# A tile's query and key chain in the slot ahead of its old one, on one core of a Trainium2 chip

## The chip, the cores and the metric

One core of a Trainium2 chip runs the whole program in one launch. TensorE (PE) multiplies matrices, VectorE (DVE) reduces and normalises, ScalarE (ACT) evaluates functions and copies from PSUM, GpSimd (POOL) takes element-wise work, SyncE (SP) issues most DMAs. The metric is the device time of one execution in microseconds; lower is better.

## The reference

The input x is 32 sequences of 64 tokens with 256 channels, ctx_2048 has the same shape. Four residual blocks follow one another:

```python
x = x + L0_xattn(layernorm(x), mask, ctx_2048, ctx_2048, wq, wk, wv, wo)
x = x + L0_ffn(layernorm(x), w_gate, w_up, w_down)          # quantised weights and activations
x = x + L1_xattn(layernorm(x), ctx_2048, Wq, bq, Wk, bk, Wv, bv, Wo, bo)
x = x + L1_ffn(layernorm(x), gamma, beta, bases, slopes, output_scale)
```

The change concerns the third block (and the fourth, which runs beside it). The third takes x and ctx as images of 64 channels by 256 positions, eight heads of eight channels:

```python
q, k, v = split_heads(Wq x + bq), split_heads(Wk c + bk), split_heads(Wv c + bv)
q, k = apply_rotary(q_emb, q), apply_rotary(k_emb, k)
p = softmax(q k^T / sqrt(8));  out = Wo (p v) + bo
```

The fourth normalises again, picks one of 64 tiles of four channels for each token by signs of the normalised row, and evaluates a spline of 16 pieces there, between the least and the greatest value of the tile's tokens.

## The kernel before

The 2048 tokens are NT = 16 tiles of 128 (two sequences each). Blocks one and two run first, in a software pipeline of eight units of two tiles. Blocks three and four then run in 16 slots; slot s works on several tiles at once, and each engine has its own list, written out by hand, which it follows in order. Engines wait for one another by semaphores that count up.

In slot s before the change:
- *Front, tile s+2 (the query and key chain).* DVE takes the statistics of tile s+3 (norm_bn, norm_aggr, norm_var, ln3), POOL the power and the shift (rstd L384, shift3 L416), ACT applies them (ln3_apply L643), PE projects (proj_q L1000, proj_k L1009). ACT takes the projection out of PSUM (rope_out L652). POOL multiplies by cosine and sine and adds (split steps 0 and 1: L401, L402, L405). The sum is split into three bfloat16 parts: ACT casts (cast L662), POOL subtracts (split steps 2 and 3: L408, L411). SP stores the parts to DRAM (L337) and reads them back in another layout (the reload, L346): QS and KS, three buffers of each, tile t in buffer t % 3. This is `spread`: store Q, wait, reload Q, store K, wait, reload K; the reload of Q, and what is behind it in SP's list, also waits for the scores of the tile that had the buffer.
- *Maxima, tile s+1.* PE multiplies queries by keys (score_max L1036, eight groups m), DVE reduces each to row maxima (reduce_max L1473, 1024 columns).
- *Scores, tiles s-1 and s.* The maxima are turned (max_turn L1047), negated and copied (max_out L674) and placed by SP as an extra row of QS (max_rows L353). PE then computes scores with the maxima subtracted (score L1060), ACT exponentiates (exp L693, named soft in the slot's list). Score groups 4 to 7 of tile s-1 come first, as steps 0 to 3, then groups 0 to 3 of tile s.
- *Values, tile s-1* (values L1077, named weighted in the list; av_out L680), *output, tile s-2*: av_turn L1088, den_inverse L1480, normalize L1486, o_turn L1096, o_out L686, out_proj L1108, residual L1491, ln4 and ln5 (ln4_apply L1498, statistics L1447, L1455, L1461), *routing, tiles s-3 and s-4*: ln5_apply L1509, scale5 L429, shift5 L435, signs L439, route_sign L668, tiles L1515, sums L1520, cluster L1525, key L1532, best L1537, onehot L1541, route_mask L422, slice L1546, add4 L443.

Scores and maxima share a ring of three PSUM buffers, two banks each, in the fixed order score step 0, maxima 0, score step 1, maxima 1 and so on (`score_buf`, `buf_free`): each takes the buffer used three places earlier in that order. So maxima k waits for the exponential of score step k-1, and score step k for the reduce of maxima k-2. The projections, the turned maxima and the output projection take turns in one further bank, MISC.

Ahead of slot 0, tiles 0 and 1 run the chain together with the last units; tile 0's maxima follow, then proj_q(2); the rest of tile 2's chain is in slot 0.

Of the kernel before, what the change touches and what calls it, by code (L numbers as in the profile page):

```python
# [64 lines left out]
parts_stored vz_ready  # L65
# [14 lines left out]
def decoder_kernel(nc, A, out):  # L80
    with ExitStack() as ctx:
# [213 lines left out]
        def _(sp):  # L295
# [33 lines left out]
            def spread(t, u, w):  # L329

                sv = scr[u].rearrange("(a r) (par c g) t -> a par c r (g t)", a=2, par=2, c=HC)
                for a in range(2):
                    n = t * 2 + a
                    sp.wait_ge(sem["parts_ready"], n + 1)
                    for at, m, piece in ((0, 3, 0), (3, 2, 1), (5, 1, 2)):
                        src = (parts[:, a, piece:piece + 1, :].to_broadcast([P, m, D]) if a else parts[:, a, 0:m, :])
                        sp.dma_start(scr[u][6 * a + at:6 * a + at + m].rearrange("r p t -> p r t"),  # L337
                                     src).then_inc(sem["parts_stored"], 16)
                    if a == 0:
                        if not (isinstance(t, int) and t < NBUF):  # L340

                            sp.wait_ge(sem["sT_psum"], (t - (NBUF - 1)) * GRANULES)
                    sp.wait_ge(sem["parts_stored"], (n + 1) * (16 * STORES))
# [32 lines left out]
        def _(pool):  # L376
# [82 lines left out]
            for t in range(2):  # L459
# [8 lines left out]
            rstd("ln3", ve3[:, :], rs3[:, :], 2)  # L468
            shift3(2)

            def slot(s):
                if live(s - 3):
                    add4(s - 3)
                if live(s + 2):
                    split(s + 2, 0, 0)
                    split(s + 2, 0, 1)
                    split(s + 2, 0, 2)
                if live(s + 3):
                    rstd("ln3", ve3[:, :], rs3[:, :], s + 3)
                if live(s + 2):  # L480
                    split(s + 2, 0, 3)
                if live(s + 3):
                    shift3(s + 3)
                if live(s + 2):
                    split(s + 2, 1, 0)
                    split(s + 2, 1, 1)
                if live(s - 4):
                    route_mask(s - 4)
                if live(s + 2):
                    split(s + 2, 1, 2)  # L490
                if live(s - 3):
                    scale5(s - 3)
                if live(s + 2):
                    split(s + 2, 1, 3)
                if live(s - 3):
                    shift5(s - 3)
                    signs(s - 3)
                if live(s - 2):
                    rstd("ln4", ve4[:, 0:1], rs4[:, 0:1], s - 2)
                    rstd("ln5", ve4[:, 1:2], rs4[:, 1:2], s - 2)  # L500
# [54 lines left out]
        def _(act):  # L555
# [100 lines left out]
            def cast(t, a, i):  # L656
# [3 lines left out]
                if i == 0 and not (isinstance(t, int) and t == 0):  # L660
                    act.wait_ge(sem["parts_stored"], (n - 1) * (16 * STORES))
# [80 lines left out]
            unit(UNITS + 1, 1)  # L742
            ln3_apply(2)

            def slot(turn, off):
                s = tile(turn, off)[0]
                here = s if isinstance(s, int) else (turn, off)
                last, this, front = live(s - 1), live(s), live(s + 2)
# [19 lines left out]
                if live(s - 2):
                    o_out(s - 2)
                soft(1)  # L770
                if live(s + 3):
                    ln3_apply(s + 3)
                soft(2)
                if front:
                    cast(s + 2, 1, 0)
                soft(3)
                if front:
                    cast(s + 2, 1, 1)
                soft(4)
                soft(5)  # L780
                soft(6)
                if live(s - 3):
                    route_sign(s - 3)
# [47 lines left out]
        def _(pe):  # L831
# [159 lines left out]
            def proj_q(t):  # L991
# [5 lines left out]
                if not isinstance(t, int) or t > 0:  # L997
                    pe.wait_ge(sem["vz_ready"], t)
# [13 lines left out]
            def proj_v(t, u, w):  # L1012
                pe.wait_ge(sem["rope_k"], t + 1)
                if not isinstance(t, int) or t > 3:
# [84 lines left out]
            def out_proj(t):  # L1099

                if live(t + 4):
                    pe.wait_ge(sem["rope_k"], t + 5)
# [55 lines left out]

            for m in range(MAXG):
                score_max(*tile(0, 0), m, -1)  # L1160
            proj_q(2)


            def slot(turn, off):
# [19 lines left out]

                if live(s - 2):
                    av_turn(s - 2)
                scores(0)
                if this:
                    max_turn(s)
                if live(s + 2):  # L1190
# [737 lines left out]
```

## Time and profile before

| what | us |
|---|---|
| runs, median of 3 (lowest to highest) | 584.3 (582.69 to 591.28) |
| profiled execution, its own time | 581.97 |
| its span | 579.9 |
| PE, DVE, ACT, POOL busy | 439.2, 438.3, 311.6, 220.6 |

The span runs from the first to the last recorded instruction of the profiled execution; the execution's own time has 2.1 us more around it. Busy time is the union of an engine's instruction intervals. PE's granted clock is given in shares of full speed. The first 250 us are blocks one and two, the slots run from about 252 to 530, and the last 50 are the end of block four and the stores.

### The profile page before, as it was taken

What the parts mean: (1) busy time and instruction counts of PE and PEld (TensorE: products, weight loads), DVE (VectorE), ACT (ScalarE), POOL (GpSimd) and SP (SyncE); (2) the same over time, 40 slices, a digit from 0 to 9 for tenths busy, and PEclk for the clock granted to TensorE, in tenths of its full rate; (3) what the DMA queues carried; (4) which work ended last, traced back from release to release, by engine and by line L of the source; (5) the groups of instructions that cost most, each with busy time, mean ns of one, the idle gap of its engine ahead of it and who ended that gap; (6) DMA issues with size and microseconds to landing.
All of it is one profiled execution on the core that took longest, in us unless ns stands there. A gap on an engine that the chain in (4) does not pass through costs nothing.

```text
span 579.9 us, 10305 instructions
## 1 busy us (share of the span) xinstructions
PE 439.2 (76%) x3546; PEld 270.4 (47%) x3546; DVE 438.3 (76%) x1027; ACT 311.6 (54%) x551; POOL 220.6 (38%) x343
## 2 busy tenths in 40 slices
PE   3788896989899866554898898788887988878120
PEld 2566674767667634322444444344443443334020
DVE  3567789677877664574568899799998998855886
ACT  1222543453454425322678888688887786556214
POOL 3100000000000014234436778777777576364510
PEclk9776999899999979765589999899999998779655
DMA  8931010101101000222333334333344233000004
GB/s 269 288 129 36 2 37 1 36 3 33 36 0 37 27 2 27 81 83 65 92 111 109 115 112 114 105 98 107 115 121 119 87 110 99 21 2 1 1 0 145
DMA packets 48217, 43.15 MB, mean 74 GB/s; under 512 B 4333, under 2 KB 44461, under 8 KB 48045
## 3 DMA queue, kind: packets, MB, share of 16 engines
q1 hardware_dynamic: 39213, 36.29, 21.2%
q10 hardware_dynamic: 8960, 6.29, 3.9%
q8 instruction: 25, 0.41, 0.3%
q14 instruction: 19, 0.16, 0.1%
HBM read 27.73 MB, written 14.68 MB: 73 GB/s over the span
## 4 chain that ended last, share of the span: by engine, by line
PE 45%; DVE 15%; issue 11%; ACT 11%; POOL 8%; DMA 7%; SPq 2%; POOLq 1%; DVEq 0%; ACTq 0%
PE bank L1077 8%; PE big L942 8%; DVE lookf L1473 5%; DMA scr<-parts 3%; DMA KS<-scr 3%; PE twin L909 3%; PE twin L898 3%; PE big L1060 3%; PE twin L850 2%; PE big L1036 2%; PE twin L857 2%; PE bank L867 2%; ACT wattn L652 2%; POOL wattn L405 1%; POOL wattn L401 1%
## 5 line engine op out<-in xcount | busy, mean ns | idle before, releaser
L384 POOL TENSOR_TENSOR rs<-ve,halfneg 128x1 f32<-128x1 f32 (+1 forms) x64 | 37.9, 593 | 232.7 <-DVE ve L1285 187.9
L1473 DVE TENSOR_REDUCE lookf<-big 128x4 bf16<-128x1024 f32 x85 | 102.0, 1217 | 25.8 <-PE big L1036 25.3
L693 ACT ACTIVATE PB<-big 128x1024 f32<-128x1024 f32 x86 | 87.2, 1021 | 15.6 <-PE big L1060 15.2
L1077 PE MATMUL bank<-PB,VZ 128*32 128x256 f32 x1024 | 71.3, 411 | 0.1
L1473 DVE TENSOR_REDUCE lookf<-twin 128x4 bf16<-128x1024 f32 x43 | 52.4, 1218 | 8.2 <-PE twin L1036 7.9
L942 PE MATMUL big<-PB,xhT 128*128 128x416 f32 x128 | 50.9, 543 | 0.0
L693 ACT ACTIVATE PB<-twin 128x1024 f32<-128x1024 f32 x42 | 42.9, 1021 | 9.5 <-PE twin L1060 9.5
L615 ACT ACTIVATE outf<-big,aGh 128x832 f32<-128x832 f32 x16 | 15.3, 954 | 56.3 <-PE big L942 51.5
L1077 PEld LDWEIGHTS bank<-PB,VZ 128*32 128x32 f32 x1024 | 29.7, 115 | 28.5 <-issue 15.4
L401 POOL TENSOR_TENSOR wattn<-wattn,cos 128x256 f32<-128x256 f32 x32 | 23.6, 737 | 49.0 <-ACT wattn L652 49.0
L1036 PE MATMUL big<-KS,QS 48*128 48x256 bf16 x340 | 36.2, 303 | 6.2 <-DMA KS<-scr 3.5
L1060 PE MATMUL big<-QS,KS 49*128 49x256 bf16 x344 | 36.1, 292 | 4.8 <-DVE lookf L1473 4.3
L662 ACT CAST parts<-wattn 128x256 bf16<-128x256 f32 x64 | 25.8, 404 | 22.4 <-POOL wattn L405 12.2
L942 PEld LDWEIGHTS big<-PB,xhT 128*128 128x128 f32 x128 | 26.0, 204 | 18.8 <-issue 17.6
L1371 DVE SCALAR_TENSOR_TENSOR outf<-outf 128x832 f32<-128x832 f32 x16 | 16.4, 1025 | 21.7 <-ACT outf L617 21.6
L408 POOL TENSOR_TENSOR wattn<-wattn,parts 128x256 f32<-128x256 f32 x32 | 21.6, 673 | 22.4 <-ACT parts L662 22.4
L652 ACT ACTIVATE wattn<-bank,bias 128x256 f32<-128x256 f32 x60 | 25.2, 471 | 7.2 <-PE bank L1000 4.0
L942 PE MATMUL big<-wgT,xqT 128*128 128x416 bf16 x64 | 15.2, 364 | 13.3 <-DVE outf L1374 13.3
L411 POOL TENSOR_TENSOR parts<-wattn,parts 128x256 bf16<-128x256 f32 x32 | 21.4, 669 | 9.5 <-ACT parts L662 9.4
L1060 PEld LDWEIGHTS big<-QS,KS 49*128 49x128 bf16 x344 | 10.5, 96 | 30.9 <-DVE lookf L1473 15.4
L405 POOL TENSOR_TENSOR wattn<-wattn 128x256 f32<-128x256 f32 x32 | 23.3, 728 | 2.5
L1036 PEld LDWEIGHTS big<-KS,QS 48*128 48x128 bf16 x340 | 15.3, 103 | 18.8 <-DMA KS<-scr 4.5
(214 smaller groups left out, 1013.1 us busy)
## 6 DMA issues: line engine op xcount, KB each, us to landing
scr<-parts SPq DMA_DIRECT2D x32, 192.0 KB, 2.2
QS<-scr SPq DMA_DIRECT2D x32, 192.0 KB
KS<-scr SPq DMA_DIRECT2D x32, 192.0 KB
scr<-parts SPq DMA_DIRECT2D x32, 128.0 KB, 2.3
kT<-in_ctxT ACTq DMA_DIRECT2D x16, 128.0 KB, 2.4
vb<-in_ctx ACTq DMA_DIRECT2D x16, 128.0 KB, 2.7
PB<-in_slopes_row SPq DMA_DIRECT2D x1, 2048.0 KB, 8.5
cst<-in_ctx ACTq DMA_DIRECT2D x16, 128.0 KB, 2.1
```

Source lines behind the costliest of these rows:

```text
L384: nc.gpsimd.tensor_tensor(rs, ve, halfneg[:, 0:w], ALU.pow).then_inc(sem[name + "_rstd"], 1)
L401: nc.gpsimd.tensor_tensor(rope[:, a, 0, :], rope[:, a, 0, :], cos[:, :], ALU.mult)
L405: nc.gpsimd.tensor_tensor(qk[:, a, :], rope[:, a, 0, :], rope[:, a, 1, :], ALU.add).then_inc(sem["qk_sum"], 1)
L408: nc.gpsimd.tensor_tensor(qkr[:, a, :], qk[:, a, :], parts[:, a, 0, :], ALU.subtract).then_inc(sem["rest1"], 1)
L652: last = nc.scalar.activation(rope[:, a, i, :], proj_bank(t)[:, i * D:(i + 1) * D], ACT.Identity, bias=bias[:, 2 * a + i:2 * a + i + 1])
L662: nc.scalar.copy(parts[:, a, i, :], (qkr if i else qk)[:, a, :]).then_inc(sem["part2" if i else "part1"], 1)
L693: nc.scalar.activation(PB[:, k, :], buf.rearrange("p s n -> p (s n)"), ACT.Exp, scale=float(HC) ** -0.5).then_inc(sem["exp_ready"], 1)
L942: last = mm(dst[:, f, :], src[:, c, j * P:(j + 1) * P], w[:, c, f * FH:(f + 1) * FH], start=c == 0, stop=c == DC - 1)
L1036: last = mm(buf[:, par, i * D:(i + 1) * D], QS[u][r:r + 48, b, pair, tt * P:(tt + 1) * P], KS[u][r:r + 48, b, pair, :], start=True, stop=True)
L1060: last = mm(buf[:, par, st * D:(st + 1) * D], KS[u][r:r + 49, b, pair, st * P:(st + 1) * P], QS[u][r:r + 49, b, pair, :], start=True, stop ...
L1077: last = mm(AV[32 * g:32 * g + 32, half * D:(half + 1) * D], VZ[u][:, st * 4 + g, at:at + 32], PB[:, 4 * half + g, par * 512 + st * D:par ...
L1473: V.tensor_reduce(col, buf.rearrange("p a (i n) -> p a i n", i=2), AX, ALU.max).then_inc(sem["max_ready"], 1)
```

## The change

The front moves one slot ahead: in slot s the chain now works on tile s+3 instead of s+2 (statistics on s+4), from the normalisation to the store of the parts. The reload stays where it was, tile s+2 in slot s. So `spread` is cut into `store` and `spread`. The store count, one semaphore before, is now one for each half. Tile 2's whole chain stands ahead of slot 0, with proj_q(2) in front of tile 0's maxima, proj_k(2) behind the third of them, and proj_q(3) behind the eighth. The values' projection (proj_v, v_out) stays with tile s+2. Every engine's list in the slot gets a new order, and the waits that hand MISC on follow it. No operation is added or removed.

```diff
@@ SP
+            def store(t, u, w):
+                for a in range(2):
+                    sp.wait_ge(sem["parts_ready"], t * 2 + a + 1)
+                    for at, m, piece in ((0, 3, 0), (3, 2, 1), (5, 1, 2)):
...
+                        sp.dma_start(scr[u][6 * a + at:6 * a + at + m].rearrange("r p t -> p r t"),
+                                     src).then_inc(sem[f"parts_stored{a}"], 16)
+            def spread(t, u, w):
...
+                if t >= NBUF:
+                    sp.wait_ge(sem["sT_psum"], (t - (NBUF - 1)) * GRANULES)
+                for a in range(2):
+                    sp.wait_ge(sem[f"parts_stored{a}"], (t + 1) * (16 * STORES))
                     for par in range(2):
...
-            spread(*tile(0, 0))
-            spread(*tile(0, 1))
+            for t in range(NBUF):
+                store(*tile(0, t))
+                spread(*tile(0, t))
             def slot(turn, off):
                 if live(tile(turn, off)[0]):
                     max_rows(*tile(turn, off))
-                if live(tile(turn, off + 2)[0]):
+                if NBUF <= tile(turn, off + 2)[0] < NT:
                     spread(*tile(turn, off + 2))
+                if live(tile(turn, off + 3)[0]):
+                    store(*tile(turn, off + 3))
@@ POOL: slot(s), the new order (conditions left out)
+ add4(s-3); split(s+3,0,0); split(s+3,0,1); route_mask(s-4); scale5(s-3); shift5(s-3)
+ rstd("ln3", s+4); split(s+3,0,2); shift3(s+4); signs(s-3); split(s+3,1,0); split(s+3,1,1)
+ rstd("ln4", s-2); split(s+3,0,3); split(s+3,1,2); split(s+3,1,3); rstd("ln5", s-2)
@@ ACT: slot(s), the new order
+ rope_out(s+3,0); soft(0); max_out(s); soft(1); soft(2); o_out(s-2); rope_out(s+3,1); cast(s+3,0,0)
+ soft(3); cast(s+3,0,1); ln3_apply(s+4); load_ctx(s+4); route_sign(s-3); soft(4); soft(5)
+ cast(s+3,1,0); soft(6); cast(s+3,1,1); v_out(s+2); soft(7); av_out(s-1)
@@ PE
             def proj_q(t):
-                    pe.wait_ge(sem["vz_ready"], t)
+                    pe.wait_ge(sem["vz_ready"], min(t, 2) if t < 4 else t - 1)
+                if t == 3:
+                    pe.wait_ge(sem["rope_k"], 3)
             def proj_k(t, u, w):
-                if not isinstance(t, int) or t >= 2:
-                    pe.wait_ge(sem["maxT_ready"], t - 1)
+                if t >= 3:
+                    pe.wait_ge(sem["maxT_ready"], t - 2)
             def max_turn(t):
-                if live(t + 2):
-                    pe.wait_ge(sem["rope_q"], t + 3)
+                if live(t + 3):
+                    pe.wait_ge(sem["rope_q"], t + 4)
+            proj_q(2)
             for m in range(MAXG):
                 score_max(*tile(0, 0), m, -1)
-            proj_q(2)
+                if m == 2:
+                    proj_k(*tile(0, 2))
+            proj_q(3)
@@ PE: slot(s), the new order
+ maxima(0); scores(0); av_turn(s-2); max_turn(s); scores(1); scores(2); maxima(1); proj_k(s+3); o_turn(s-2)
+ maxima(2); maxima(3); scores(3); weighted(0,2); out_proj(s-2); weighted(2,2); maxima(4); scores(4); scores(5)
+ proj_v(s+2); weighted(4,2); scores(6); maxima(5); maxima(6); weighted(6,2); maxima(7); scores(7); proj_q(s+4)
@@ DVE
+            norm_stats("ln3", 2)
             for m in range(MAXG):
                 reduce_max(0, m, score_buf(-1, m, 1))
-            norm_stats("ln3", 2)
+                if m == 3:
+                    norm_stats("ln3", 3)
@@ DVE: slot(s), the new order
+ key(s-4); maxima(0); best(s-4); bn ln3(s+4); den_inverse(s-2); onehot(s-4); normalize(s-2); aggr ln3(s+4)
+ ln5_apply(s-3); maxima(1); var ln3(s+4); maxima(2); maxima(3); residual(s-2); slice(s-4); bn ln4(s-2)
+ tiles(s-3); aggr ln4(s-2); sums(s-3); var ln4(s-2); maxima(4); ln4_apply(s-2); cluster(s-3); bn ln5(s-2)
+ maxima(5); aggr ln5(s-2); maxima(6); var ln5(s-2); maxima(7)
```

In the slots' lists the order is written as one line for several calls; the lists before are in the functions printed above.

## Rows read from the trace of the kernel before

**Rows 1.** The page's parts 1 and 2: busy time by engine; granted clock in 40 slices.

```profile
PE 439.2 (76%) x3546; PEld 270.4 (47%) x3546; DVE 438.3 (76%) x1027; ACT 311.6 (54%) x551; POOL 220.6 (38%) x343
...
PEclk9776999899999979765589999899999998779655
```

**Rows 2.** Windows view, one slot a row; columns: length, each engine's busy time, clock, DMA.

```profile
268.60:284.90 16.30, 12.16 (x66) 6.20 (x66) 10.08 (x12) 8.41 (x16) 7.69 (x13) 0.50 0.34 99
284.90:302.40 17.50, 15.85 (x146) 7.81 (x146) 10.00 (x10) 12.65 (x21) 7.74 (x13) 0.73 0.34 99
348.10:363.30 15.20, 13.25 (x150) 6.97 (x150) 14.79 (x33) 12.93 (x22) 12.10 (x20) 1.00 0.38 107
363.30:381.60 18.30, 15.10 (x150) 7.32 (x150) 14.88 (x33) 12.99 (x22) 12.17 (x20) 0.91 0.35 104
```

**Rows 3.** Timeline around a slow slot: start, length, engine, line, operation; then wait and releaser.

```profile
357.75 1.51 SPq L337 DMA_DIRECT2D scr<-parts  x3
...
362.61 1.36 SPq L346 DMA_DIRECT2D KS<-scr  x2
...
367.68 0.39 PE L1036 MATMUL big<-KS,QS 48*128 48x256 bf16 x4 [1.61 <-DMA KS<-scr]
...
368.11 1.23 DVE L1473 TENSOR_REDUCE lookf<-big 128x4 bf16<-128x1024 f32 x1 [1.69 <-PE big L1036]
```

**Rows 4.** The page's costliest groups: busy time, mean ns of one, then idle time before.

```profile
L693 ACT ACTIVATE PB<-big 128x1024 f32<-128x1024 f32 x86 | 87.2, 1021 | 15.6 <-PE big L1060 15.2
...
L401 POOL TENSOR_TENSOR wattn<-wattn,cos 128x256 f32<-128x256 f32 x32 | 23.6, 737 | 49.0 <-ACT wattn L652 49.0
...
L662 ACT CAST parts<-wattn 128x256 bf16<-128x256 f32 x64 | 25.8, 404 | 22.4 <-POOL wattn L405 12.2
...
L408 POOL TENSOR_TENSOR wattn<-wattn,parts 128x256 f32<-128x256 f32 x32 | 21.6, 673 | 22.4 <-ACT parts L662 22.4
...
L652 ACT ACTIVATE wattn<-bank,bias 128x256 f32<-128x256 f32 x60 | 25.2, 471 | 7.2 <-PE bank L1000 4.0
```

**Rows 5.** Timeline of DVE in a fast slot.

```profile
357.53 0.42 DVE L1447 BATCH_NORM_STATS2 st<-xall 128x6 f32<-128x256 f32 x1
...
358.02 0.06 DVE L1454 MEMSET hold<- 128x1 f32 x1
...
361.73 1.21 DVE L1473 TENSOR_REDUCE lookf<-big 128x4 bf16<-128x1024 f32 x1
...
362.86 0.41 DVE L1515 TENSOR_REDUCE tsc<-wk 128x64 f32<-128x256 f32 x1
```

**Rows 6.** Timeline of DVE: two instructions of L1509, one of L1498.

```profile
318.28 0.41 DVE L1509 TENSOR_SCALAR kT<-kT,mv,rs 128x256 f32<-128x256 f32 x1
...
350.43 0.64 DVE L1509 TENSOR_SCALAR kT<-kT,mv,rs 128x256 f32<-128x256 f32 x1
...
359.41 0.41 DVE L1498 TENSOR_SCALAR kT<-xall,mv,rs 128x256 f32<-128x256 f32 x1
```

**Rows 7.** Timeline of POOL, ACT and DVE at the start; the last row is slot 14's.

```profile
252.55 0.72 POOL L401 TENSOR_TENSOR wattn<-wattn,cos 128x256 f32<-128x256 f32 x1
...
256.45 0.67 POOL L411 TENSOR_TENSOR parts<-wattn,parts 128x256 bf16<-128x256 f32 x1 [0.52 <-ACT parts L662]
...
263.52 0.56 POOL L384 TENSOR_TENSOR rs<-ve,halfneg 128x1 f32<-128x1 f32 x1 [6.40 <-DVE ve L1461]
...
267.24 0.84 ACT L652 ACTIVATE wattn<-bank,bias 128x256 f32<-128x256 f32 x2 [2.17 <-PE bank L1000]
...
271.73 1.22 DVE L1473 TENSOR_REDUCE lookf<-big 128x4 bf16<-128x1024 f32 x1 [6.79 <-PE big L1036]
...
288.42 2.35 DVE L1473 TENSOR_REDUCE lookf<-big 128x4 bf16<-128x1024 f32 x2 [4.25 <-PE big L1036]
...
304.75 1.23 DVE L1473 TENSOR_REDUCE lookf<-twin 128x4 bf16<-128x1024 f32 x1 [1.64 <-PE twin L1036]
...
497.12 1.23 DVE L1473 TENSOR_REDUCE lookf<-twin 128x4 bf16<-128x1024 f32 x1 [0.77 <-PE twin L1036]
```

More of the change, by code:

```diff
@@ L457, in _ @@
             unit(UNITS)
-            for t in range(2):
+            for t in range(3):
                 rstd("ln3", ve3[:, :], rs3[:, :], t)
@@ L466, in _ @@
             pool.wait_ge(sem["sig_ready"], 1)
-            rstd("ln3", ve3[:, :], rs3[:, :], 2)
-            shift3(2)
+            rstd("ln3", ve3[:, :], rs3[:, :], 3)
+            shift3(3)
             def slot(s):
@@ L742, in _ @@
             unit(UNITS + 1, 1)
+            load_ctx(*tile(0, 3))
             ln3_apply(2)
+            rope_out(2, 0)
+            cast(2, 0, 0)
+            rope_out(2, 1)
+            cast(2, 0, 1)
+            cast(2, 1, 0)
+            cast(2, 1, 1)
+            ln3_apply(3)
             def slot(turn, off):
@@ L1012, in proj_v @@
             def proj_v(t, u, w):
[L1013 to L1014 removed]
+                pe.wait_ge(sem["rope_k"], min(t + (2 if t > 1 else 1), NT))
+                if t > 3:
                     pe.wait_ge(sem["x3_ready"], t - 3)
@@ L1640, in maxima @@
                         reduce_max(s + 1, m, score_buf(here, m, 1))
+                if done:
+                    route_key(s - 4)
+                maxima(0)
+                if done:
+                    route_best(s - 4)
                 if ahead:
-                    norm_bn("ln3", s + 3)
+                    norm_bn("ln3", s + 4)
                 if back:
                     den_inverse(s - 2)
-                if ahead:
-                    norm_aggr("ln3", s + 3)
+                if done:
+                    route_onehot(s - 4)
                 if back:
@@ L1650, in slot @@
                 if ahead:
[L1651 to L1654 removed]
+                    norm_aggr("ln3", s + 4)
                 if route:
                     ln5_apply(s - 3)
[L1657 to L1659 removed]
+                maxima(1)
+                if ahead:
+                    norm_var("ln3", s + 4)
+                maxima(2)
+                maxima(3)
                 if back:
                     residual(s - 2)
[L1662 to L1665 removed]
+                if done:
+                    route_slice(s - 4)
                 if back:
@@ L1668, in slot @@
                     norm_bn("ln4", s - 2)
+                if route:
+                    route_tiles(s - 3)
+                if back:
                     norm_aggr("ln4", s - 2)
+                if route:
+                    route_sums(s - 3)
+                if back:
                     norm_var("ln4", s - 2)
+                maxima(4)
+                if back:
+                    ln4_apply(s - 2)
+                if route:
+                    route_cluster(s - 3)
+                if back:
+                    ln5_bn(s - 2)
                 maxima(5)
                 if back:
-                    ln4_apply(s - 2)
-                    ln5_bn(s - 2)
                     norm_aggr("ln5", s - 2)
+                maxima(6)
+                if back:
                     norm_var("ln5", s - 2)
-                maxima(6)
                 maxima(7)
-                if route:
-                    route_tiles(s - 3)
-                if done:
-                    route_slice(s - 4)
-                if route:
-                    route_sums(s - 3)
-                    route_cluster(s - 3)
             for s in range(NT):
```

146 lines of the change are left out of this document (64 added, 82 removed).

## The prediction

> **What bounds the kernel now.** The page's busy times and its 40 slices come first. PE and DVE are both busy 76% of the span, an average over an earlier stage that the change leaves alone and the sixteen slots that it rewrites; PE's clock falls in the stretch where the two meet [rows 1]. So I read slot by slot, from the evacuation of one tile's turned maxima (L674) to the next, with the windows view. A fast slot is 15.20 us and DVE is busy 14.79 of it: DVE bounds it, with 0.41 idle; PE, ACT and POOL have 1.95, 2.27 and 3.10 to spare [rows 2]. From 302.4 to 493.7 there are twelve slots: nine of 15.2 to 15.5, two of 18.30 (one is shown), one of 17.5. A slow slot has no more work than a fast one (DVE 14.88 against 14.79), so its 3.1 us is waiting.
>
> The timeline of that slow slot names the wait. The key parts' store is issued at 357.75, the reload of KS only at 362.61, and the maxima matmuls that need it run at 367.68, released by that reload; DVE stands 1.69 us for them [rows 3]. PE's granted clock falls to 0.91 of full speed over the slot (1.00 in the fast one), so some matmuls ran at the lower of its two levels, 1.2 GHz, and the rest of the 3.1 us is lost there [rows 2]. From the first to the last of the twelve "first maximum of a slot" rows, 304.75 to 497.12, the mean slot is 192.37 / 12 = 16.03 us [rows 7].
>
> The first two slots are different: the clock is 0.50 and 0.73, DVE has only about 10 us of work each, and it stands 6.79 us before tile 1's maxima and 4.25 before tile 2's [rows 2, 7].
>
> **The change, part by part.**
>
> *The reload.* After the change a tile's parts are stored one slot ahead, and the reload waits only for the eighth score group of the tile whose buffers it takes. That group now stands fourth among the scores; ACT reaches its exponential after two rope_outs (0.84 each: two ops of about 0.42), three exponentials of 1.02, max_out and o_out (taken as casts) and a cast of 0.40 [rows 4], so PE issues it about 5 us into the slot. Four reload DMAs follow; from issue of KS to the matmul that it freed took 5.07 us with its landing [rows 3], Q's pair ahead adds about 1.4. So KS lands by 11.5 and its reader, maxima(0) of the next slot, comes at about 14.6: 3 us of cover. Without that cover the old price returns: 3.1, 3.1 and 2.3 in the three long slots.
>
> *SP's queue.* Order in a slot: max_rows(s), spread(s+2), store(s+3). Behind the store's wait for POOL's third key part stand the next slot's max_rows and reload. POOL's list up to that part is rstd, add4 and the two halves of the chain with routing between; at 0.73 for a product and 0.67 for a difference it ends near 12.4 of the slot, the store issue (1.5, [rows 3]) near 14, and the maxima to be placed exist only 2 us into the next slot. The store lands by about 17, the reload wants it at 14.6 + 5 = 19.6. Both hidden, by 2.6 us.
>
> *DVE's order.* The same instructions, but pairs that wait for each other now have something between them. bn_stats (0.42) to its aggregate is 0.49 start to start, while a reduce of 1.21 is followed by an independent one after 1.13: 0.08 before its end [rows 5]. A dependent pair thus costs at most 0.15 more than two independent ones, at least 0. Seven adjacent pairs are split (key/best, sums/cluster, ln4 bn/aggr and aggr/var, ln4_apply/ln5 bn, ln5 bn/aggr and aggr/var); at 0.10, since four are short, 0.7 a slot. 15.20 - 0.7 = 14.5 with today's idle, 14.1 without it.
>
> *New waits on DVE.* Two are close. tiles(s-3) needs POOL's list down to signs, then ACT's sign. POOL starts at 0.9, when rope_out is done: three ops of split(0) 2.2 and the mask 0.7 (as a product) to 3.8, scale5 and shift5 1.5, rstd 0.56, a difference 0.67, shift3 (one column, taken as half an rstd) 0.3, signs 0.73: 7.5; the sign, taken as one op of rope_out, ends at 8.0 [rows 4, 7]. DVE arrives after four maxima (4 x 1.13) and twelve smaller ops. The 25 smaller ones share 14.79 - 8 x 1.21 = 5.1, 0.2 each; the twelve hold the longest, I give them 3.4: 7.9. ln4_apply needs rstd ln4, which stands behind split(1,0) and split(1,1): 7.5 + 2.2 + 0.56 = 10.3; DVE arrives four small ops and a maximum later, at 9.8. Together 0.1 to 0.7; I take 0.4 in place of most of today's 0.41. Slot: 14.6 (floor 14.1, ceiling 15.2 if the waits eat all the split pairs give).
>
> The row of ln5_apply is lengthened from 0.41 to 0.64 when POOL is at work beside it, ln4_apply stays 0.41 [rows 6]. The Trainium skill, page "SBUF — State Buffer", section "Who interferes with whom", says that a tensor_scalar in a two-port mode and a GpSimd instruction lock each other out entirely; the trace agrees that there is a loss, but with 0.23 less than a whole POOL instruction. By that rule ln4_apply, now beside POOL's splits, could wait a whole one of 0.74; by the row I leave it at 0.
>
> *Tile 2's chain ahead of slot 0.* proj_q(2) now stands on PE ahead of tile 0's maxima, so those wait for it. POOL is still on tile 1's keys until 256.45 + 0.67 = 257.12. From rstd to rope_out took 267.24 - 263.52 = 3.72, so rope_out(2) is at 260.9, done 261.7. One half of the chain with its casts took 257.12 - 252.55 = 4.57 [rows 7]; two take 9.1: 270.9. rstd(3) to proj_q(3)'s end is 3.72 again: 274.6, and the first maxima of tile 1 at 275.0 instead of 271.73: 3.3 lost. Tile 0's maxima and the norm between them (8 x 1.14 + 0.8 from 261.2) end at 271.2, inside that. Given back in slot 0: maxima(0) follows proj_q at once, no longer behind max_turn and proj_k, which is DVE's 4.25 wait. Slot 0 was 288.42 - 271.73 = 16.7; 16.7 - 4.25 = 12.4: tile 2 at 287.4, up to 289 if score groups now stand between the maxima, against 288.42 [rows 7]. Slot 1 loses its 1.64 wait ahead of 304.75 too, but PE is busy 15.85 of 17.50 there at the low clock [rows 2], so I allow it 1. Tile 3 then at 303 to 306 against 304.75. I take 0.5 gained; bounds 3 gained, 4 lost.
>
> *The end.* Slots 13 to 15 have no chain left to run; slot 14 may shorten, the last ones wait for score and value matmuls as before. I take 0, with 2 either way.
>
> **Sum.** 581.97 (the profiled run's own time; its span is 579.9, 2.1 lie around it; the median is 584.3, 2.3 higher). Twelve slots: 12 x 14.6 = 175.2 against 192.37, a gain of 17.2. Start 0.5. 581.97 - 17.7 = 564.3, said as 564.
>
> **Rivals.**
> - *The moved waits take the split pairs' gain (0.18).* Slot 15.2 throughout, only the slow slots go: 192.37 - 182.4 = 10: 572. For it: both chains above end within 0.6 of DVE's arrival. Against: POOL has 3.1 us spare.
> - *The start is not given back (0.08).* PE, in order, stands for proj_q(2) and the 3.3, and at the low clock slots 0 and 1 stay 16.5 long: 564 + 0.5 + 3.3 + 4 = 572.
> - *DVE and POOL hold each other up (0.07).* ln4_apply grows by the 0.23 that ln5_apply shows, to 0.74 at worst: 12 x 0.23 = 2.8, 12 x 0.74 = 8.9: 567 to 573. The rule of "SBUF — State Buffer" above would make it the upper end.
> - *The change does not do what it says (0.05).* The reload stays late, because its wait for the scores comes at 8 rather than 5 us; the three long slots stay long: 564 + 8.5 = 572.5.
> - *Slower (0.07).* POOL finishes the key parts after the next slot has begun. Then max_rows(s+1) stands behind store(s+3) on SP and scores(4) waits. It decides when the third key part comes later than about 17.5 of a slot instead of 12.4; each us beyond adds one a slot. With slots of 17.1: 582 + 12 x 1.07 = 595.
>
> **How the numbers follow.** The forecast has 0.55: 564, by itself 556 (slot 14.1, start 3 better) to 570. The rivals lie at 567 to 574, the slower one at 595. Leaving out the slower one, the range is 556 to 577: the 573 of the worst of the others and the start's 4. A measurement here tells about 2% from no change, 11.7 us, so 572.6 is the border to the median. Faster by over 2%: 0.55, the port case, and half of the two at 572: 0.72. Within 2%: 0.20. Slower: 0.08.
>
> **What would show it.** Right: no KS reload as releaser of maxima matmuls in the slots after the second; windows of 14.3 to 15 with clock 1.00 throughout and DVE still at 14 or more; first maxima of tile 1 near 275, of tile 3 near 304. Wrong: DVE idle before L1498 or L1515 above 0.7 a slot, with POOL or ACT as releaser; L1498 longer than 0.41; a clock below 1.00 from the fourth slot on; matmuls L1060 waiting for a DMA.

## The result, and the profile after

The changed kernel takes 563.52 us (median of 4 runs, 558.94 to 567.72) against 584.88 for the kernel before (4 runs beside it): a ratio of 0.959, 95% interval 0.948 to 0.970. The ratio is of the means and leaves out the slowest run of the changed kernel, which lies over 1.5% above its fastest. The profiled execution took 562.45, with a span of 560.6 against 579.9.

First the page of the changed kernel, parts 1, 2 and 4 (busy time by engine, the clock granted in 40 slices, the chain that ended last by engine), to be read beside [rows 1]:

```profile
PE 433.2 (77%) x3546; PEld 272.4 (49%) x3546; DVE 434.4 (77%) x1027; ACT 307.9 (55%) x551; POOL 221.4 (39%) x343
...
PEclk9777978799999997985658999999999999989555
...
DVE 39%; PE 32%; issue 11%; ACT 9%; POOL 6%; DMA 2%; POOLq 1%; SPq 0%; DVEq 0%; ACTq 0%
```

PE's busy time fell by 6.0 and DVE's by 3.9, far less than the 19.3 us of span: most of what went was waiting. In the clock's row the steady slots have 9 throughout, where the row before has an 8 in the middle and 8, 7, 7 towards the end; DVE now makes 39% of the chain that ended last and DMA 2% (15% and 7% on the page before). Then the windows view, with the columns of [rows 2]: the changed kernel's first slot and two of its steady slots.

```profile
279.54:293.63 14.09, 12.76 (x72) 6.09 (x72) 10.37 (x14) 8.89 (x16) 8.14 (x14) 0.50 0.34 100
...
349.61:364.31 14.70, 13.35 (x150) 7.03 (x150) 14.70 (x33) 12.81 (x24) 12.19 (x21) 1.00 0.39 118
364.31:379.02 14.71, 13.35 (x150) 7.02 (x150) 14.71 (x33) 12.81 (x23) 12.21 (x21) 1.00 0.40 120
```

There is no long slot any more: the eight from 334.90 to 452.55 are all 14.7, at the higher of the two clocks throughout (1.00), and DVE has no idle time in them. The timeline of the slot from 364.31 (start, length, engine, line, operation) shows what fills it:

```profile
365.10 0.72 POOL L409 TENSOR_TENSOR wattn<-wattn 128x256 f32<-128x256 f32 x1
365.26 0.62 DVE L1559 TENSOR_SCALAR vb<-key,kmax 128x64 f32<-128x64 f32 x1
...
368.37 1.37 SPq L347 DMA_DIRECT2D QS<-scr  x2
...
369.78 0.64 SPq L347 DMA_DIRECT2D KS<-scr  x1
...
372.58 0.55 POOL L388 TENSOR_TENSOR rs<-ve,halfneg 128x1 f32<-128x1 f32 x1
373.10 0.67 POOL L415 TENSOR_TENSOR parts<-wattn,parts 128x256 bf16<-128x256 f32 x1
373.17 0.75 DVE L1516 TENSOR_SCALAR kT<-xall,mv,rs 128x256 f32<-128x256 f32 x1
...
373.80 3.74 SPq L335 DMA_DIRECT2D scr<-parts  x6
...
377.18 0.39 PE L1049 MATMUL big<-KS,QS 48*128 48x256 bf16 x4
377.38 0.73 POOL L447 TENSOR_TENSOR xall<-xall,kT 128x256 f32<-128x256 f32 x1
...
377.84 0.35 DVE L1550 SCALAR_TENSOR_TENSOR key<-tsc,key 128x64 f32<-128x64 f32 x1
```

Two things are to be seen. KS's reload leaves SP at 369.78, 7.4 us ahead of its reader at 377.18, and ahead of the store; in [rows 3] it left 5.07 ahead, and the reader waited for it. And three of DVE's instructions are long: ln4_apply (L1516) 0.75, onehot (L1559) 0.62 and key (L1550) 0.35, against 0.41, 0.24 and 0.22 in the kernel before. Each started while a POOL instruction ran, and ended 0.05 to 0.15 after that instruction's end (373.77, 365.82, 378.11). In the kernel before, ln4_apply is in [rows 6] and onehot (L1541 there) is this row:

```profile
350.99 0.24 DVE L1541 TENSOR_SCALAR vb<-key,kmax 128x64 f32<-128x64 f32 x1
```

The last view is the timeline of the start, to be read beside [rows 7]: the end of the earlier stage in the kernel before (its first line), then in the changed kernel the same instruction, proj_q(3), the first maxima of tiles 1, 2 and 3, and slot 14's.

```profile
252.14 0.48 DVE L1400 SCALAR_TENSOR_TENSOR xall<-bank,bD,xall 128x256 f32<-128x256 f32 x1 [3.42 <-PE bank L971]
...
255.65 0.48 DVE L1418 SCALAR_TENSOR_TENSOR xall<-bank,bD,xall 128x256 f32<-128x256 f32 x1 [3.42 <-PE bank L982]
...
276.04 2.07 PE L1013 MATMUL bank<-xn,wqb 128*128 128x256 f32 x4 [3.87 <-ACT xn L647]
...
278.69 1.22 DVE L1491 TENSOR_REDUCE lookf<-big 128x4 bf16<-128x1024 f32 x1 [3.79 <-PE big L1049]
...
292.29 1.22 DVE L1491 TENSOR_REDUCE lookf<-big 128x4 bf16<-128x1024 f32 x1 [0.99 <-PE big L1049]
...
306.61 1.23 DVE L1491 TENSOR_REDUCE lookf<-twin 128x4 bf16<-128x1024 f32 x1 [0.29 <-PE twin L1049]
...
479.31 1.21 DVE L1491 TENSOR_REDUCE lookf<-twin 128x4 bf16<-128x1024 f32 x1
```

The earlier stage, which the change leaves alone, began its last such instruction at 252.14 in the profile before and at 255.65 here. Over the thirteen profiles of this study it lies between 251.73 and 256.91, so the 3.51 lie within this scatter. With one profile of the kernel before, an effect of the change on this stage can be neither shown nor excluded; the start is read from that instruction on: to the first maxima of tile 1 19.6 before and 23.0 now, of tile 2 36.3 and 36.6, of tile 3 52.6 and 51.0. The span's 19.3 are then: 3.5 lost in the earlier stage, 1.6 gained up to tile 3, 192.37 - 172.70 = 19.7 in the twelve slots, 82.8 - 81.3 = 1.5 at the end.

### The profile page after: what moved, and what is told of

It is laid out like the page before. It is cut to its first block, busy times and chain, and to the rows that moved or that the text cites. A ratio compares the mean times of both kernels' runs of the same rounds, so it can differ in the third digit from the quotient of the medians.

```text
span 560.6 us, 10304 instructions
## 1 busy us (share of the span) xinstructions
PE 433.2 (77%) x3546; PEld 272.4 (49%) x3546; DVE 434.4 (77%) x1027; ACT 307.9 (55%) x551; POOL 221.4 (39%) x343
## 4 chain that ended last, share of the span: by engine, by line
DVE 39%; PE 32%; issue 11%; ACT 9%; POOL 6%; DMA 2%; POOLq 1%; SPq 0%; DVEq 0%; ACTq 0%
DVE lookf L1491 19%; PE big L953 8%; PE twin L861 2%; PE twin L920 2%; PE twin L909 2%; PE twin L868 2%; PE bank L878 2%; DVE st L1465 2%; PE bank L1092 1%; ACT outf L621 1%; ACT outf L619 1%; DVE kT L1516 1%; DVE kT L1527 1%; POOL rs L388 1%; DVE xs L1564 1%
## 5 line engine op out<-in xcount | busy, mean ns | idle before, releaser
L697 ACT ACTIVATE PB<-big 128x1024 f32<-128x1024 f32 x86 | 86.5, 1018 | 19.7 <-PE big L1075 19.5
L1092 PE MATMUL bank<-PB,VZ 128*32 128x256 f32 x1024 | 68.9, 389 | 2.2 <-ACT ob L690 2.2
L619 ACT ACTIVATE outf<-big,aGh 128x832 f32<-128x832 f32 x16 | 15.2, 953 | 57.8 <-PE big L953 53.0
L1075 PE MATMUL big<-QS,KS 49*128 49x256 bf16 x344 | 33.9, 281 | 10.3 <-DVE lookf L1491 9.6
L1092 PEld LDWEIGHTS bank<-PB,VZ 128*32 128x32 f32 x1024 | 27.4, 110 | 28.0 <-issue 12.6
L405 POOL TENSOR_TENSOR wattn<-wattn,cos 128x256 f32<-128x256 f32 x32 | 23.6, 738 | 39.7 <-ACT wattn L656 39.7
L1049 PE MATMUL big<-KS,QS 48*128 48x256 bf16 x340 | 33.8, 290 | 4.1 <-DVE lookf L1491 2.0
L953 PEld LDWEIGHTS big<-PB,xhT 128*128 128x128 f32 x128 | 26.7, 210 | 19.5 <-issue 18.4
L1013 PE MATMUL bank<-xn,wqb 128*128 128x256 f32 x60 | 19.6, 455 | 10.9 <-ACT xn L647 10.7
L415 POOL TENSOR_TENSOR parts<-wattn,parts 128x256 bf16<-128x256 f32 x32 | 21.4, 669 | 10.8 <-ACT parts L666 10.8
L1075 PEld LDWEIGHTS big<-QS,KS 49*128 49x128 bf16 x344 | 13.1, 96 | 25.9 <-DVE lookf L1491 20.8
L1049 PEld LDWEIGHTS big<-KS,QS 48*128 48x128 bf16 x340 | 14.0, 99 | 21.4 <-issue 9.4
```

The source lines that it names most:

```text
L405: nc.gpsimd.tensor_tensor(rope[:, a, 0, :], rope[:, a, 0, :], cos[:, :], ALU.mult)
L415: nc.gpsimd.tensor_tensor(parts[:, a, 2, :], qkr[:, a, :], parts[:, a, 1, :], ALU.subtract).then_inc(sem["parts_ready"], 1)
L697: nc.scalar.activation(PB[:, k, :], buf.rearrange("p s n -> p (s n)"), ACT.Exp, scale=float(HC) ** -0.5).then_inc(sem["exp_ready"], 1)
L953: last = mm(dst[:, f, :], src[:, c, j * P:(j + 1) * P], w[:, c, f * FH:(f + 1) * FH], start=c == 0, stop=c == DC - 1)
L1049: last = mm(buf[:, par, i * D:(i + 1) * D], QS[u][r:r + 48, b, pair, tt * P:(tt + 1) * P], KS[u][r:r + 48, b, pair, :], start=True, stop=True)
L1075: last = mm(buf[:, par, st * D:(st + 1) * D], KS[u][r:r + 49, b, pair, st * P:(st + 1) * P], QS[u][r:r + 49, b, pair, :], start=True, stop ...
```

## The experiments

Two theories stood at the outset. The prediction's: the early reload removes the long slots, and the split pairs shorten all of them. The rival, out of the trace after: DVE and POOL hold each other up, and this took part of the gain. All kernels below are the changed kernel with the edit shown. Slot lengths are means over four steady slots, and over twelve where they scatter (late_reload, reload_plus2). Each ratio is to runs of the kernel before that stood beside it.

| kernel | us, median | ratio to before, 95% | slot, us |
|---|---|---|---|
| changed kernel | 563.5 | 0.959 (0.948 to 0.970) | 14.70 |
| late_reload | 675.0 | 1.151 (1.140 to 1.162) | 23.6 |
| reload_plus2 | 600.5 (one run) | | 17.3 |
| pairs_adjacent | 573.2 | 0.977 (0.969 to 0.985) | 15.36 |
| ln4_clear | 562.5 | 0.957 (0.949 to 0.965) | 14.59 |
| onehot_clear | 565.1 | 0.964 (0.956 to 0.971) | 15.19 |
| ln4_clear_2 | 555.0 | 0.942 (0.935 to 0.949) | 13.96 |
| waits_only | 566.0 | 0.965 (0.959 to 0.971) | 14.85 |
| start_q3 | 560.9 | 0.953 (0.946 to 0.960) | 14.71 |
| start_sp | 559.1 | 0.953 (0.947 to 0.959) | 14.72 |
| both | 554.5 | 0.940 (0.933 to 0.947) | 13.95 |
| both_sp | 552.7 | 0.941 (0.937 to 0.945) | 13.93 |

**The reload.**

```diff
 (SP, slot) max_rows(s)
-spread(s + 2); store(s + 3)
+store(s + 3); spread(s + 2)
```

> SP's order alone is turned round: in each slot the store of tile s+3 is queued ahead of the reload for tile s+2, everything else as in the changed kernel. If the early reload is what removed the long slots, the four reload DMAs now leave SP only after the last of the six store DMAs, about 13.2 us into a slot of 14.7 (373.80 + 3.74 - 364.31), the KS pair 1.4 later, and the first maxima matmul of the next slot waits for them: in the kernel before, 5.07 us passed from the issue of KS to that matmul, so it would run at 19.6 in place of 14.4. Twelve to thirteen slots of 18 to 20 us instead of 14.7, 600 to 630 us in all, KS as releaser of the maxima matmuls, and a granted clock under 1.00. Rival: the long slots had another cause and DVE's order alone removed them: slots stay under 15.2, at most 570 us.

The slots are 22 to 25 us and the clock of one is 0.71: the direction was right, the size too small. The timeline of one slot, its last store issues, the reload, and PE behind it:

```profile
419.95 3.14 SPq L335 DMA_DIRECT2D scr<-parts  x4
...
424.63 1.33 SPq L347 DMA_DIRECT2D KS<-scr  x2
...
430.47 0.61 PE L1049 MATMUL big<-KS,QS 48*128 48x256 bf16 x4 [8.01 <-DMA KS<-scr]
```

From KS's issue to its reader 5.84 passed, not 5.07, and the expectation counted from the slot's border (L678), while the loop runs from reader to reader, 1.8 earlier: 13.2 + 1.8 + 1.4 + 5.8 = 22.2. The slot shown has 24.2 from reader to reader: from the reader before (406.30) to the end of the last store issue 16.8 passed in place of 15.0. At its lower clock PE was busy 16.1 us of the slot in place of 13.4; that this makes the rest was not tested. How much cover the changed kernel has was asked by delaying the reload alone:

```diff
 (SP, spread)
-sp.wait_ge(sem["sT_psum"], (t - (NBUF - 1)) * GRANULES)
+sp.wait_ge(sem["sT_psum"], (t - (NBUF - 1)) * GRANULES + 2)
```

> The reload's wait alone: it waits for two score groups more than it needs, so it leaves SP after scores(5) instead of scores(3). In the changed kernel's slot the first maxima matmul runs at 362.5, KS is issued 369.78, its reader of the next slot stands at 377.18; from issue to reader a KS reload took 5.07 us (before) to 5.84 (with the order of SP turned round), so the cover is 7.40 less 5.07 to 5.84, 1.6 to 2.3 us. scores(5) ends 9.3 us after the slot's first maxima matmul; the QS pair then takes 1.4, and KS to reader 5.1 to 5.8: slots of 16.1 to 16.8 us if the reload decides from that point on, 580 to 590 us in all, with KS as releaser in every slot. Rival: the cover is larger than that (landing is faster when no other transfer runs): slots stay 14.7.

```profile
402.62 1.33 SPq L347 DMA_DIRECT2D KS<-scr  x2
...
408.36 0.39 PE L1049 MATMUL twin<-KS,QS 48*128 48x256 bf16 x4 [1.16 <-DMA KS<-scr]
```

This timeline shows the reload and its reader, 5.74 apart, waiting for it. The slots are 16.1 to 18.5, 17.3 in the mean, where 16.1 to 16.8 was expected, and the time is 600.5, not 580 to 590: the reload decides, as was said, but it took longer. In this run 5.7 to 7.2 passed from KS's issue to the reader that waited for it, with the next store issued 1.4 behind that reload (4.0 in the changed kernel); in late_reload, with no store near, 5.4 to 6.2. Of the changed kernel's 7.40 that leaves 0.2 to 2.0: the cover is no more than about two us, and at times next to nothing. In both_sp one steady slot's reader waited 0.67 for a KS that had been issued 7.44 earlier.

**DVE's pairs.**

```diff
 (DVE, slot)
-key, maxima(0), best, ... bn ln4, tiles, aggr ln4, sums, var ln4, maxima(4), ln4_apply, cluster, bn ln5, maxima(5), aggr ln5, maxima(6), var ln5
+maxima(0), key, best, ... tiles, bn ln4, aggr ln4, var ln4, sums, cluster, maxima(4), ln4_apply, bn ln5, aggr ln5, var ln5, maxima(5), maxima(6)
```

> DVE's order alone: the seven pairs that wait for each other stand next to each other again (key/best, ln4 bn/aggr, aggr/var, sums/cluster, ln4_apply/ln5 bn, ln5 bn/aggr, aggr/var); what the other engines do is unchanged. DVE is busy without a gap in the changed kernel's slots of 14.70, so the prediction's price of 0.10 a pair would show in full: slots of 15.4, 12 to 13 of them, 8 to 9 us more, 571 to 573; at the upper bound of 0.15 a pair 15.75 and 577. Rival: the pairs cost nothing, because the next instruction starts before the last one ends either way, and the slot's 0.5 us went with the waits of the old order: 14.7 to 14.8, under 565.

Windows view, one steady slot:

```profile
348.33:363.69 15.36, 13.49 (x152) 6.94 (x154) 15.10 (x33) 12.85 (x23) 12.25 (x21) 1.00 0.38 113
```

0.66 more a slot, although ln4_apply, now beside no POOL instruction, is back at 0.40. Its 0.35 and key's 0.05 less, cluster's 0.13 and onehot's 0.07 more make 0.20 less of lengthening: the seven pairs cost 0.86, or 0.12 each. The steps agree: an independent instruction starts 0.08 before the last one ends, a dependent one 0.03 to 0.04 after. As this kernel keeps the early reload, it is also the reload's part without the split pairs: 573 against 586, with 0.5 of lengthening a slot left in it and no long slot among its steady ones.

**DVE and POOL.** First two edits of POOL's order, each meant to leave POOL still while an instruction of DVE runs.

```diff
 (ln4_clear: POOL, slot)
-add4(s - 3); split(s + 3, 0, 0)
+split(s + 3, 0, 0)
-rstd("ln4", s - 2); split(s + 3, 0, 3)
+rstd("ln4", s - 2); add4(s - 2); split(s + 3, 0, 3)
```

> POOL's order alone: the addition of the normalised tile (add4) moves from the head of the next slot to right behind rstd(ln4). It needs the result of DVE's ln4_apply, so POOL stands still while ln4_apply runs, and its first operation in the next slot waits for ACT, so that DVE's key runs alone too. If DVE's two instructions are lengthened by the POOL operation that runs when they start, ln4_apply goes from 0.75 to 0.41 and key from 0.35 to 0.21, the slot from 14.70 to 14.2 to 14.3, and the time falls by 5 to 6 us, to about 558. Rival: the length has to do with the place in DVE's order (its semaphores, the maxima ahead), not with POOL: 0.75 and 0.35 stay, the slot is 14.7 or longer, for POOL's chain comes 0.7 later.

```diff
 (onehot_clear: POOL, slot)
-split(s + 3, 0, 1); route_mask(s - 4)
+route_mask(s - 4); split(s + 3, 0, 1)
```

> POOL's order alone: the mask product, which waits for DVE's onehot, moves ahead of the addition of the query half (third operation of the slot becomes the fourth). POOL stands still while onehot runs: 0.62 to 0.24, if a POOL operation in progress is what lengthens it. ln5_apply then starts beside the query half's addition (0.72) in place of the mask (0.64) and may lose up to 0.3 of that. Slot 14.70 to 14.3 to 14.6, 1.5 to 5 us less, 558 to 562. Rival, not POOL: 0.62 stays, slot 14.7.

In both the instruction that was aimed at became short, and in neither did the slot follow. Windows view and timeline of ln4_clear:

```profile
363.73:378.33 14.60, 13.27 (x152) 6.86 (x154) 14.02 (x34) 12.49 (x23) 12.08 (x21) 1.00 0.41 121
```

```profile
372.22 0.41 DVE L1514 TENSOR_SCALAR kT<-xall,mv,rs 128x256 f32<-128x256 f32 x1 [0.31 <-POOL rs L388]
...
375.56 1.10 PE L1011 MATMUL bank<-xn,wqb 128*128 128x256 f32 x4 [0.89 <-ACT VZ L638]
...
377.03 1.23 DVE L1489 TENSOR_REDUCE lookf<-big 128x4 bf16<-128x1024 f32 x1 [0.27 <-PE big L1047]
```

DVE's work fell by 0.68, more than the 0.48 expected: ln4_apply is 0.41, key 0.22, and onehot, by the shift of POOL's list, 0.22 too. But DVE now arrives before POOL's rstd(ln4) is done (0.31) and before PE has issued the next maxima (0.27), since proj_q ahead of them waits for ACT's value copy. In onehot_clear the length only moved:

```profile
363.61 0.15 DVE L1560 TENSOR_SCALAR vb<-key,kmax 128x64 f32<-128x64 f32 x1
...
372.08 0.73 POOL L412 TENSOR_TENSOR wattn<-wattn,parts 128x256 f32<-128x256 f32 x1
372.19 0.69 DVE L1544 SCALAR_TENSOR_TENSOR key<-csc,ckey 128x64 f32<-128x64 f32 x1
```

onehot is 0.15, but cluster (L1544) has met a POOL instruction and takes 0.69 in place of 0.21, and ln4_apply waits 0.38 for rstd and is 0.75 as before: a slot of 15.19, and a wrong expectation. The next kernel takes ln4_clear's two new waits away as well, and its counterpart takes them away without moving add4.

```diff
 (ln4_clear_2: ln4_clear, and; waits_only: the changed kernel, and)
 (POOL, slot; in ln4_clear_2 add4(s - 2) then stands behind split(s + 3, 1, 1))
-split(s + 3, 1, 0); split(s + 3, 1, 1); rstd("ln4", s - 2)
+split(s + 3, 1, 0); rstd("ln4", s - 2); split(s + 3, 1, 1)
 (ACT, slot)
-cast(s + 3, 1, 1); v_out(s + 2)
+v_out(s + 2); cast(s + 3, 1, 1)
```

> With add4 behind rstd(ln4) DVE's work fell to 14.02 us a slot, but the slot only to 14.60: DVE stood 0.31 for POOL's rstd(ln4) and 0.27 for the first maxima, which PE reached late because proj_q waited 0.89 for ACT's value copy behind a cast that waited 1.32 for POOL. Here, on top of that, rstd(ln4) goes ahead of the second half of the key product on POOL (0.73 earlier) and the value copy ahead of the last cast on ACT. If those two waits are what holds the slot, it becomes 14.0 to 14.2 and the time falls by 5 to 8 us against the changed kernel, 556 to 559. Rival: ln4_apply now starts beside the key sum (0.73) and is lengthened again, to 0.5 to 0.75, or PE (13.27 busy) or POOL's chain give the next wait: 14.4 to 14.6, 561 to 563.

> The changed kernel with two of the three edits of the best slot so far (rstd(ln4) ahead of the key product's sum on POOL, the value copy ahead of the last cast on ACT), and add4 left where it was. In the changed kernel DVE has no idle time in a slot, so taking away waits can give nothing as long as its instructions stay long: ln4_apply would start beside the key sum (ends about 0.25 after its start) and the third query part beside cluster, so the length moves from ln4_apply (0.75) to cluster (0.21); key stays 0.35 and onehot 0.62. Slot 14.6 to 14.8, 562 to 565 us. Rival: the 0.64 a slot between 14.60 and 13.96 came from these two edits and add4 adds nothing: 14.0 to 14.2, 556 us.

Windows view of ln4_clear_2, then the timeline of waits_only:

```profile
360.92:374.90 13.98, 13.27 (x154) 6.99 (x152) 13.98 (x33) 12.68 (x24) 12.08 (x21) 1.00 0.42 120
```

```profile
357.30 0.42 DVE L1516 TENSOR_SCALAR kT<-xall,mv,rs 128x256 f32<-128x256 f32 x1
357.53 0.72 POOL L415 TENSOR_TENSOR parts<-wattn,parts 128x256 bf16<-128x256 f32 x1
357.64 0.69 DVE L1543 SCALAR_TENSOR_TENSOR key<-csc,ckey 128x64 f32<-128x64 f32 x1
```

With all three edits the slot is 13.96, DVE full again with shorter instructions. With two of them it is 14.85, a little over the expected 14.6 to 14.8: ln4_apply is short, cluster is long instead. The two theories are told apart: the instructions' length comes from POOL's work beside them, and the waits matter only once the length is gone (the two edits add 0.15 to the changed kernel and take 0.64 from ln4_clear). What each of these two gives by itself was not tested.

**The start.**

```diff
 (start_q3) POOL: rstd("ln3", 3), shift3(3) ahead of the splits of tile 2; DVE: norm_stats("ln3", 3) ahead of tile 0's maxima
 ACT: ln3_apply(3) behind rope_out(2, 0)
 PE, tile 0's maxima
+if m == 5: proj_q(3)
-proj_q(3)                (behind all eight)
 (start_sp: start_q3, and) SP
-store(2); spread(2); max_rows(0)
+store(2); max_rows(0); spread(2)
```

> The start alone: the statistics, rstd and shift of tile 3 go ahead of tile 2's rotation chain on POOL, the application of the norm on ACT behind the first rope_out of tile 2, and proj_q(3) on PE between the sixth and seventh maxima group of tile 0. In the prediction POOL's chain of tile 2, then rstd(3) to proj_q(3) (3.7 us), sets the first maxima of tile 1. If so, those come 3 to 4 us earlier (measured from the end of the earlier stage, 255.65 to 278.69 = 23.0: now 19 to 20), and if nothing else takes it up in the first slots the time falls by as much, to 559 to 561. Rival: slot 0 has its own bound (the low clock, tile 3's chain), so the first maxima of tile 2 come no earlier: 562 to 565.

> The start again: with proj_q(3) early, the first maxima of tile 1 came 10.0 us after those of tile 0 (14.5 in the changed kernel), but those of tile 2 stayed where they were (28.1 after, against 28.6): the scores of tile 0 waited 5.15 for the turned maxima's row, whose DMA was issued 3.7 late (275.25, maxima turned out at 271.53) because SP had the reload of tile 2 ahead of it. Here SP's queue has that row ahead of the reload of tile 2; nothing else is changed. If the queue was the new wait, tile 2's first maxima come 24 to 25 us after tile 0's and the time falls by 3 to 4: 556 to 558. Rival: the low clock and tile 3's chain hold slot 0: still 28.

Timeline of start_q3: the turned maxima, two issues of SP, PE's scores, the first maxima of tile 2.

```profile
271.53 0.37 ACT L678 ACTIVATE mxT<-bank 16x256 bf16<-16x256 f32 x1 [0.56 <-PE bank L1062]
...
273.87 1.33 SPq L347 DMA_DIRECT2D KS<-scr  x2
...
275.25 1.36 SPq L354 DMA_DIRECT2D QS<-mxT  x2
...
280.59 1.04 PE L1075 MATMUL big<-QS,KS 49*128 49x256 bf16 x8 [5.15 <-DMA QS<-mxT]
...
288.26 1.22 DVE L1492 TENSOR_REDUCE lookf<-big 128x4 bf16<-128x1024 f32 x1 [0.99 <-PE big L1049]
```

Tile 0's maxima were turned out 4.5 earlier, and slot 0 gave it back: the row of maxima stood on SP behind the reload of tile 2, and PE's scores waited 5.15 for it. The median of 560.9 lies within what was expected, but by chance: from the earlier stage's end to the span's end this kernel takes 305.7 and the changed kernel 304.9. The same rows of start_sp:

```profile
274.34 0.37 ACT L680 ACTIVATE mxT<-bank 16x256 bf16<-16x256 f32 x1 [0.55 <-PE bank L1064]
...
275.29 1.38 SPq L354 DMA_DIRECT2D QS<-mxT  x2
...
278.12 1.33 SPq L347 DMA_DIRECT2D KS<-scr  x2
...
278.81 0.61 PE L1077 MATMUL big<-QS,KS 49*128 49x256 bf16 x4 [0.56 <-DVE lookf L1494]
...
287.09 1.23 DVE L1494 TENSOR_REDUCE lookf<-big 128x4 bf16<-128x1024 f32 x1 [0.99 <-PE big L1051]
```

From the earlier stage's end to tile 2's first maxima it is now 287.09 - 254.92 = 32.2, against 36.2 in start_q3 and 36.6 in the changed kernel: SP's queue was the wait. (What the expectation calls tile 2's first maxima, 28.1 and 28.6 after tile 0's, is the turning out of tile 1's; here that comes 24.1 after.) Of the 4.0 against start_q3 the median shows 1.7 (559.1, expected 556 to 558); in the profiled execution one of the last slots was 1.5 longer than in the changed kernel, at a clock of 0.89.

> The two before this one together: slots of 14.0 to 14.2 and the start 3 to 4 us shorter, if both hold and do not meet: 551 to 556 us. Rival: the start's gain is taken up by the first slots and the slot stays at 14.5: 559 to 562.

> The best slot (add4 behind rstd(ln4), rstd(ln4) and the value copy earlier) with this start. Slots of 13.95, as before; if the start's 3 to 4 us hold, 550 to 552 us. Rival: the first slots take them up, 554 to 555.

Both holds the slot of 13.95, and its 554.5 is that of ln4_clear_2: the start's gain is taken up, as in start_q3. Both_sp ends at 552.7 (551.2 to 553.6), better than the kernel before by 5.9% and than the changed kernel by 1.9%. Expected were 550 to 552. From the earlier stage's end to the span's end it takes 550.7 - 256.9 = 293.8, ln4_clear_2 551.8 - 253.6 = 298.2 and the changed kernel 560.6 - 255.7 = 304.9. The runs' times alone do not tell both_sp from both.

## Why the prediction was right, and where it was not

- *What bounds.* Right. DVE bounded the fast slots and still does; the long ones were the reload [rows 2, 3]. The prediction took their lengths as given; the trace before shows where they come from. Of its twelve slots the three long ones are those where the last key part and KS's issue lie furthest apart. POOL's last key part, SP's issues behind it and KS's issue, ahead of a slot of 15.2 and ahead of one of 18.3:

```profile
341.22 0.67 POOL L411 TENSOR_TENSOR parts<-wattn,parts 128x256 bf16<-128x256 f32 x1
...
345.52 1.36 SPq L346 DMA_DIRECT2D KS<-scr  x2
...
435.80 0.67 POOL L411 TENSOR_TENSOR parts<-wattn,parts 128x256 bf16<-128x256 f32 x1
436.03 1.39 SPq L346 DMA_DIRECT2D QS<-scr  x2
437.47 1.51 SPq L337 DMA_DIRECT2D scr<-parts  x3
...
442.08 1.36 SPq L346 DMA_DIRECT2D KS<-scr  x2
```

  Start to start 4.30 here and 6.28 there; the three long slots have 6.20, 6.28 and 5.56, the others 4.3 to 5.4. In the first two of the three it began with Q: its reload left SP 8.2 and 8.6 into the slot ahead, in place of 6.8, although the scores that it also waits for had ended at 6.4 and 6.5, as in the other slots, so Q's store had landed late. Behind that reload the key store was issued 0.6 and 1.0 later than the usual 0.70 after the part's start. From its last issue to KS's 3.6 to 3.9 passed in all three, in the others 1.9 to 3.8. Why these stores took longer no run showed.
- *The reload.* Right in kind. KS's leaves SP 5.5 into the slot, forecast 6.4, but the reader comes at 12.9, not 14.6, and from issue to reader 5.4 to 7.2 passed in late_reload and reload_plus2, not 5.07: the cover is 0.2 to 2.0 us where 3 was forecast. The next slot's first maxima stand ahead of its border, which the step overlooked.
- *SP's queue.* Right for the steady slots: the last store issue ends 13.2 into the slot, forecast near 14. That the same queue could hold up the start was seen only in start_q3.
- *DVE's order.* Right: 0.10 a pair was forecast, 0.12 measured, 0.86 a slot instead of 0.7. The row at 358.02 [rows 5], read as the aggregate, is a memset; the aggregate (L1455) starts at 357.99, so the bound by that reading is 0.12, not 0.15. And 0.25 of the 0.41 idle of the fast slot were these pairs' own gaps, of 0.03 to 0.04 each: "14.1 without it" took them off twice.
- *New waits on DVE.* Wrong by the 0.4 they were given: there are none. POOL and ACT were earlier than worked out (the sign ends 6.6 into the slot, not 8.0; rstd(ln4) 8.8, not 10.3). DVE came earlier too (at 7.1 and 8.9, not 7.9 and 9.8), but by less: its lengthened instructions held it up. The wait was there all the same, 0.04 below the surface: rstd(ln4) ends at 373.13, ln4_apply starts at 373.17. When DVE's instructions became shorter in ln4_clear it came out with 0.31.
- *DVE beside POOL.* This step failed. From ln5_apply's 0.64 [rows 6] it concluded a loss of 0.23 at most, "less than a whole POOL instruction", and charged nothing; the case stood as a rival with 0.07. Against the kernel before, ln4_apply, onehot and key cost 0.34, 0.38 and 0.13 more a slot, ln5_apply 0.12 and cluster 0.05 less: 0.68 in all. The 0.23 was the rest of a POOL instruction that had begun 0.18 before ln5_apply's 350.43:

```profile
350.25 0.67 POOL L408 TENSOR_TENSOR wattn<-wattn,parts 128x256 f32<-128x256 f32 x1 [0.51 <-ACT parts L662]
```

  It ended at 350.92 and ln5_apply at 351.07, the same 0.15 later as ln4_apply in the changed kernel: the length follows the end of POOL's instruction and is no fixed loss. That is the rule of the Trainium skill, page "SBUF — State Buffer", section "Who interferes with whom": whoever is first has the shared ports for its whole instruction, and the other is fully blocked. The prediction set the row against the rule; the runs agree with the rule, with one thing more: of the 0.41 that ln4_apply takes alone only 0.15 comes after POOL's end. The page adds that an instruction of DVE with two inputs in SBUF meets any POOL instruction that reads SBUF. Cluster and key are of that kind, and 0.69 for cluster's 0.21 beside POOL agrees.
- *The slot.* 15.20 - 0.86 - 0.31 + 0.68 = 14.71; measured 14.70, forecast 14.6. The 0.31 are two waits that the fast slot before had and the changed slot has not, ahead of the residual (0.12) and of a maximum (0.03), each with the 0.08 of overlap lost there. The figure was right by luck, since errors met: 0.4 of new waits that were not there and more gain from the pairs on one side, 0.7 of length on the other. Without the length it is 14.0; ln4_clear_2 has 13.96.
- *The twelve slots.* 172.70 against 175.2. The two first and the two last of them are 13.2 to 13.9, because part of the work has not begun or has ended (POOL is busy 9.3 us of the first and 5.2 of the last, 12.2 of a steady slot); the forecast gave all of them 14.6. By the slots' borders, which give 19.5, the eight between gained 10.4, of which 6.2 are the excess of two long ones, the first two 3.4 and the last two 5.7.
- *The start.* Right. 22.9 to tile 1's first maxima from the earlier stage's end was forecast and 23.0 came; tile 2 within its bounds; tile 3 1.6 earlier where 0.5 was taken. That POOL's chain of tile 2, then proj_q(3), set it, start_q3 showed.
- *The end.* 1.5 gained, 0 forecast with 2 either way.
- *The sum.* The change gained 22.8 in the two profiled executions, 17.7 was forecast; the earlier stage took 3.5 of it back. That the total agrees is in part this chance; the medians, which differ by 21.4, lie between. Its chances have a slip on which nothing rests: 0.55, 0.07 and half of 0.26 are 0.75, not 0.72.

## What to carry to other kernels

An instruction that runs longer beside another engine's work is lost time that no idle column shows: compare the same instruction's length before and after, and what the other engine was doing at its start. Where two orders are interleaved, moving one engine's list changes which instructions meet, so a gain at one place is checked over the whole slot, and the wait that stands next is looked for in the same trace. A transfer that has been moved earlier stands in a queue ahead of something; look what waits behind it, at the start of the loop too.

## What had not been expected of the hardware

- A tensor_scalar of DVE on 256 elements took 0.41 alone and 0.75 beside a POOL instruction that had just started, and ended 0.15 after POOL's; on 64 elements (onehot) 0.15 to 0.24 in the shortest cases and 0.62 to 0.70 beside POOL; an instruction with two inputs in SBUF on 64 elements 0.21 alone and 0.69. A reduction of 256 elements (slice) stayed at 0.59 to 0.67 in all these kernels, also where a POOL instruction was running when it started (355.82 in the changed kernel).
- From the issue of KS's reload to its reader, when the reader waited, 4.55 to 5.57 passed in the kernel before, 5.35 to 6.19 in late_reload, and 5.74 to 7.15 in reload_plus2, where the next store is issued 1.4 behind the reload; whether the store is the cause was not tested.
- The unchanged earlier stage ended anywhere in 5.2 us from run to run, more than several of the effects that were looked for; only times taken from its end on could be compared.
